# Soft-MoE softmaxes from logits in one orientation: shifted copies turned once, denominators from a ones column

## The diff under test

Logits are formed once, slots on the partitions. ScalarE writes each tile less its slot's maximum to SBUF ("shifted"); TensorE turns these copies block by block back into the same PSUM banks, where the tokens then lie on the partitions. The exponent of a turned tile gives the dispatch weights directly. For the mix, VectorE finds each token's maximum from the turned tile with the slots' maxima added back (spread as a row by transposes of a broadcast column); that maximum is again spread as a row, GpSimd subtracts it from the shifted copies, and ScalarE takes their exponent with the slot's maximum as bias. Neither set of weights is normalised: `zn` and `proc` have a column of ones behind their 128 columns, so the products give the sums as a 129th column. The slots product now gives slots on the partitions; VectorE divides, and TensorE turns the result for the up products. The diff, cut to the new functions and their order (the old loop and its functions are taken out in the same places; `logit_bank(b, n)` is bank 4b + n, `xqf` is `zn`, widened to 132 columns):

```diff
+            for b in range(B):
+                pool.wait_ge(slotmax_ready, JS * (b + 1))
+                pool.tensor_scalar(slotmax[:, 1, b, :], slotmax[:, 0, b, :], -1.0, 0.0, ALU.mult, ALU.add)\
+                    .then_inc(slotpos_ready, 1)
+                pool.wait_ge(shifted_ready, JS * (b + 1))
+                pool.wait_ge(mrow_ready, b + 1)
+                for j in range(JS):
+                    pool.tensor_tensor(combP[:, b, j, :], combP[:, b, j, :], mrow[:, b, :], ALU.subtract)\
+                        .then_inc(drop_ready, 1)
...
+            def shift(b, j):
+                act.wait_ge(slotmax_ready, JS * b + j + 1)
+                act.activation(combP[:, b, j, :], logit_bank(b, j), ACT.Identity,
+                               bias=slotmax[:, 0, b, j:j + 1]).then_inc(shifted_ready, 1)
+            def dispatch_weights(b):
+                act.wait_ge(flipped, b + 1)
+                for n, i in enumerate(BY_ACT):
+                    if n >= 2:
+                        act.wait_ge(tokmax_ready, TB * b + i + 1)
+                    act.activation(dispP[:, b, i, :], logit_bank(b, i), ACT.Exp).then_inc(disp_ready, 1)
+            def combine_weights(b):
+                act.wait_ge(slotpos_ready, b + 1)
+                for j in range(JS):
+                    act.wait_ge(drop_ready, JS * b + j + 1)
+                    act.activation(combP[:, b, j, :], combP[:, b, j, :], ACT.Exp, bias=slotmax[:, 1, b, j:j + 1])\
+                        .then_inc(comb_ready, 1)
+            def take_slots_hi(b):
+                act.wait_ge(slotT_ready, b + 1)
+                act.activation(slotsTh[:, b, :], bank(SLOTT_BANK[b]), ACT.Copy, scale=beta[:, 2:3])\
+                    .then_inc(slotsTh_ready, 1)
+            def rectified(b):
                 for k in range(KF):
                     n = KF * b + k
                     act.wait_ge(up_ready, n + 1)
+                    act.activation(hT[:, b, k, :], up_bank(n), ACT.Gelu).then_inc(hT_ready, 1)
+            for j in range(JS):
+                shift(0, j)
+            take_zn_hi(1)
+            dispatch_weights(0)
+            for j in range(JS):
+                shift(1, j)
+            take_slots_hi(0)
+            dispatch_weights(1)
+            combine_weights(0)
+            take_slots_hi(1)
+            rectified(0)
+            rectified(1)
+            combine_weights(1)
...
+            def slot_largest(b, j):
+                dve.wait_ge(logit_ready, JS * b + j + 1)
+                dve.tensor_reduce(slotmax[:, 0, b, j:j + 1], logit_bank(b, j), X, ALU.max, negate=True)\
+                    .then_inc(slotmax_ready, 1)
+            def take_nmrow(b):
+                dve.wait_ge(nmrow_turned, b + 1)
+                dve.tensor_copy(nmrow[:, b, :], bank(NMROW_BANK[b])).then_inc(nmrow_ready, 1)
+            def token_largest(b):
+                dve.wait_ge(flipped, b + 1)
+                dve.wait_ge(nmrow_ready, b + 1)
+                for i in range(TB):
+                    if i in BY_ACT[0:2]:
+                        dve.wait_ge(disp_ready, TB * b + BY_ACT.index(i) + 1)
+                    if TB * b + i >= 2:
+                        dve.wait_ge(tokmax_ready, TB * b + i - 1)
+                    dve.tensor_tensor_reduce(fold[:, i % 2, :], logit_bank(b, i), nmrow[:, b, :], 1.0, -3.0e38,
+                                             ALU.subtract, ALU.max, tokmax[:, b, i:i + 1]).then_inc(tokmax_ready, 1)
+            def take_mrow(b):
+                dve.wait_ge(mrow_turned, b + 1)
+                dve.tensor_copy(mrow[:, b, :], bank(MROW_BANK[b])).then_inc(mrow_ready, 1)
+            def normalise_slots(b):
                 dve.wait_ge(slots_ready, b + 1)
+                for j in range(JS):
+                    last = dve.reciprocal(slotrd[:, b, j:j + 1], slot_bank(b, j)[:, D:D + 1])
+                last.then_inc(slotrd_ready, 1)
+                dve.wait_ge(slotrd_ready, b + 1)
+                for j in range(JS):
+                    last = dve.tensor_scalar(slotn[:, b, j, :], slot_bank(b, j)[:, 0:D], slotrd[:, b, j:j + 1], None,
+                                             ALU.mult)
+                last.then_inc(slotn_ready, 1)
+            def take_slots_lo(b):
                 dve.wait_ge(slotsTh_ready, b + 1)
+                dve.scalar_tensor_tensor(slotsTl[:, b, :], bank(SLOTT_BANK[b]), beta[:, 2:3], slotsTh[:, b, :],
                                          ALU.mult, ALU.subtract).then_inc(slotsTl_ready, 1)
+            slot_largest(0, 0)
+            slot_largest(0, 1)
+            clip_norm(1)
+            slot_largest(0, 2)
+            slot_largest(0, 3)
+            normalise(1)
+            take_nmrow(0)
+            take_zn_lo(1)
+            token_largest(0)
+            take_mrow(0)
+            for j in range(JS):
+                slot_largest(1, j)
+            normalise_slots(0)
+            take_nmrow(1)
+            take_slots_lo(0)
+            token_largest(1)
+            take_mrow(1)
+            normalise_slots(1)
+            take_slots_lo(1)
             for b in range(B):
+                dve.wait_ge(down_ready, b + 1)
+                dve.tensor_copy(proc[:, b, :, 0:D], bank(DOWN_BANK[b]).rearrange("p (j d) -> p j d", j=JS))\
+                    .then_inc(proc_ready, 1)
+            for t in range(T):
+                dve.wait_ge(mix_ready, t + 1)
+                dve.reciprocal(tokrd[:, t:t + 1], mix_bank(t)[:, D:D + 1]).then_inc(tokrd_ready, 1)
+                dve.wait_ge(tokrd_ready, t + 1)
+                dve.scalar_tensor_tensor(res[:, t, :], mix_bank(t)[:, 0:D], tokrd[:, t:t + 1],
+                                         xn[:, t, :], ALU.mult, ALU.add).then_inc(res_ready, 1)
...
+            def logits(b, j):
                 pe.wait_ge(zTh_ready, b + 1)
                 pe.wait_ge(seT_halves, 2)
+                if b == 1 and j == NMROW_BANK[0] - 4:
+                    pe.wait_ge(nmrow_ready, 1)
+                o = P * j
+                mm(logit_bank(b, j), seTh[:, o:o + P], zTh[:, b, :], start=True, stop=False)
+                mm(logit_bank(b, j), seTl[:, o:o + P], zTh[:, b, :], start=False, stop=False)
+                pe.wait_ge(zTl_ready, b + 1)
+                mm(logit_bank(b, j), seTh[:, o:o + P], zTl[:, b, :], start=False, stop=True).then_inc(logit_ready, 1)
+            def flip(b, j):
+                pe.wait_ge(shifted_ready, JS * b + j + 1)
+                blocks = [(i, j) for i in range(j)] + [(j, n) for n in range(j + 1)]
+                for i, n in blocks:
+                    last = turn(logit_bank(b, i)[:, P * n:P * n + P], combP[:, b, n, P * i:P * i + P], ident[:, :])
+                if j == JS - 1:
+                    last.then_inc(flipped, 1)
+            def slot_row(b):
+                pe.wait_ge(slotmax_ready, JS * (b + 1))
+                for j in range(JS):
+                    last = turn(bank(NMROW_BANK[b])[:, P * j:P * j + P],
+                                slotmax[:, 0, b, j:j + 1].to_broadcast([P, P]), ident[:, :])
+                last.then_inc(nmrow_turned, 1)
+            def token_row(b):
+                pe.wait_ge(disp_ready, TB * (b + 1))
+                pe.wait_ge(tokmax_ready, TB * (b + 1))
+                for i in range(TB):
+                    last = turn(bank(MROW_BANK[b])[:, P * i:P * i + P],
+                                tokmax[:, b, i:i + 1].to_broadcast([P, P]), ident[:, :])
+                last.then_inc(mrow_turned, 1)
+            def slots(b):
+                pe.wait_ge(disp_ready, TB * (b + 1))
+                pe.wait_ge(tokmax_ready, TB * (b + 1))
+                for j in range(JS):
+                    for i in range(TB):
+                        last = mm(slot_bank(b, j), dispP[:, b, i, P * j:P * j + P], zn[:, TB * b + i, 0:D + 1],
+                                  start=(i == 0), stop=(i == TB - 1))
+                last.then_inc(slots_ready, 1)
+            def turn_slots(b):
+                pe.wait_ge(slotn_ready, b + 1)
+                for j in range(JS):
+                    last = turn(bank(SLOTT_BANK[b])[:, P * j:P * j + P], slotn[:, b, j, :], ident[:, :])
+                last.then_inc(slotT_ready, 1)
             def up1(b):
                 pe.wait_ge(slotsTl_ready, b + 1)
                 pe.wait_ge(v1_halves, 2)
                 for k in range(KF):
                     n = KF * b + k
+                    if n in (2, 4):
+                        pe.wait_ge(mrow_ready, n // 2)
+                    if n >= 6:
+                        pe.wait_ge(hT_ready, n - 5)
                     c = slice(P * k, P * k + P)
+                    mm(up_bank(n), v1h[:, c], slotsTh[:, b, :], start=True, stop=False)
+                    mm(up_bank(n), v1h[:, c], slotsTl[:, b, :], start=False, stop=False)
+                    mm(up_bank(n), v1l[:, c], slotsTh[:, b, :], start=False, stop=True).then_inc(up_ready, 1)
             def down1(b):
                 pe.wait_ge(hT_ready, KF * (b + 1))
                 for j in range(JS):
```

(170 more changed lines are left out.)

15 lines of the change are left out of this document (3 added, 12 removed).

## The program it belongs to

```python
x = x + bit_linear_conv_ffn(modulate(x, cond))            # first layer: 2 x 512 tokens of 128
x2 = routed_expert_ffn(x, token_ids, cond)                # 16 experts, capacity 64, gated
# second layer's soft mixture of experts on x2; 512 slots of 128
xn = rms_norm(x2, gamma_x)
se = rms_norm(slot_embeds, gamma_slot)
logits = einsum('bsd,etd->bset', xn, se)                  # per batch 512 tokens x 512 slots
dispatch = softmax(logits, axis=1)                        # over the tokens
slots = einsum('bsd,bset->betd', xn, dispatch)
h = gelu(slots @ w1, approximate=False)                   # 128 -> 512
processed = h @ w2                                        # 512 -> 128
combine = softmax(logits.reshape(b, s, e * t), axis=-1)   # over the slots
out = x + einsum('bnd,bsn->bsd', processed, combine)
```

## Baseline

| | us |
|---|---|
| time, median of three (lowest to highest) | 136.1 (134.32 to 136.32) |
| span of the profiled execution | 131.8 |
| TensorE busy in it | 109.5 (83%) |
| VectorE busy | 88.5 (67%) |
| ScalarE busy | 69.1 (52%) |
| GpSimd busy | 55.3 (42%) |

### One profiled run, no edit

One profiled execution on the slowest core, in us unless ns is written; L12 is line 12 of the kernel. 1 busy time (PEld: TensorE's weight loads), 2 busy tenths in 40 slices (PEclk: granted clock), 3 DMA queues, 4 the chain that ended last, 5 costly groups with the idle time before them and its releaser, 6 DMA issues.

```text
span 131.8 us, 2026 instructions
## 1 busy us (share of the span) xinstructions
PE 109.5 (83%) x704; PEld 88.8 (67%) x704; DVE 88.5 (67%) x227; ACT 69.1 (52%) x131; POOL 55.3 (42%) x40
## 2 busy tenths in 40 slices
PE   0893752499554989999997999999999999999991
PEld 0792531277333768779986876878766767899991
DVE  2388999998999978759964225999975764000331
ACT  3334463899875775243296011679956839801100
POOL 7020099999999999899910012040000000000000
PEclk9999777556999999999999999999999999999999
DMA  3939999400000000000000000000000000000022
GB/s 102 270 90 351 345 289 296 135 0 0 0 5 0 2 0 0 0 5 0 0 5 0 0 0 0 2 0 0 5 0 0 0 0 0 5 0 0 5 79 80
DMA packets 7981, 6.82 MB, mean 52 GB/s; under 512 B 786, under 2 KB 6692, under 8 KB 7972
## 3 DMA queue, kind: packets, MB, share of 16 engines
q1 hardware_dynamic: 7808, 6.63, 17.0%
q10 hardware_dynamic: 164, 0.07, 0.2%
HBM read 6.18 MB, written 0.52 MB: 51 GB/s over the span
## 4 chain that ended last, share of the span: by engine, by line
PE 60%; DVE 25%; ACT 8%; issue 3%; DMA 2%; ACTq 0%; DVEq 0%
PE ps L1368 5%; PE ps L1410 5%; PE ps L1397 5%; PE ps L1377 5%; PE ps L1219 3%; PE ps L1327 3%; PE ps L1349 3%; PE ps L1222 3%; PE ps L1328 3%; DVE xqf L787 2%; DVE stat L883 2%; DMA x_sb<-in_x_dram 2%; DVE xql L972 2%; PE ps L1082 2%; PE ps L1353 2%
## 5 line engine op out<-in xcount | busy, mean ns | idle before, releaser
L497 POOL TENSOR_SCALAR permT<-slotrow,slot_id 128x1024 fp32r<-128x1024 f32 x8 | 23.2, 2921 | 0.6 <-PE ps L1222 0.6
L1068 DVE SCALAR_TENSOR_TENSOR dispT<-ps,rowsum,xn 128x128 f32<-128x128 f32 x8 | 2.8, 351 | 15.8 <-PE ps L1410 15.8
L1051 DVE TENSOR_REDUCE rowsum<-ps 128x1 f32<-128x512 f32 x16 | 11.0, 688 | 3.2 <-PE ps L1356 2.2
L678 ACT ACTIVATE hsq<-ps,rowsum 128x512 f32<-128x512 f32 x16 | 11.1, 695 | 1.6 <-DVE rowsum L1051 1.4
L487 POOL TENSOR_SCALAR perm<-iota_s,route 128x1024 fp32r<-128x1024 f32 x4 | 11.6, 2907 | 0.0
L487 POOL TENSOR_SCALAR permT<-iota_s,route 128x1024 fp32r<-128x1024 f32 x4 | 11.3, 2834 | 0.0
L1368 PEld LDWEIGHTS ps<-ident,hsq 128*128 128x128 f32 x64 | 7.9, 141 | 3.8 <-issue 1.9
L503 POOL TENSOR_TENSOR stat<-stat,neghalf 128x2 f32<-128x2 f32 x4 | 2.8, 704 | 18.0 <-DVE stat L1006 18.0
L1183 PE MATMUL ps<-ident,hr 128*128 128x128 f32 x32 | 5.1, 283 | 5.6 <-ACT hr L584 5.5
L1368 PE MATMUL ps<-ident,hsq 128*128 128x128 f32 x64 | 9.6, 272 | 0.2 <-issue 0.2
L1183 PEld LDWEIGHTS ps<-ident,hr 128*128 128x128 f32 x32 | 3.4, 140 | 7.4 <-ACT hr L584 7.2
(11 more groups left out here) (214 smaller groups left out, 292.7 us busy)
## 6 DMA issues: line engine op xcount, KB each, us to landing
wkey<-in_L_cond_w_key_dram SPq DMA_DIRECT2D x1, 2048.0 KB, 8.7
x_sb<-in_x_dram SPq DMA_DIRECT2D x2, 256.0 KB, 3.3
w_sb<-in_L_ffn_w_dram SPq DMA_DIRECT2D x2, 256.0 KB, 4.0
v<-in_L_ffn_w_dram SPq DMA_DIRECT2D x2, 256.0 KB, 9.7
out_dram<-dispT SPq DMA_DIRECT2D x4, 128.0 KB, 2.2
se<-n_L_ffn_slot_embeds_dram SPq DMA_DIRECT2D x1, 256.0 KB, 2.9
w<-in_L_cond_weight_dram ACTq DMA_DIRECT2D x1, 64.0 KB, 2.7
wr<-in_L_cond_w_recept_dram SPq DMA_DIRECT2D x1, 64.0 KB, 2.6
```

The lines of the kernel that those rows point to most:

```text
L497: pool.tensor_scalar(permT[:, j, :], slotrow[:, :], slot_id[:, j:j + 1], None, ALU.is_equal)\
L678: act.activation(prob[:, u % PR, :], bank(u % 4), ACT.Exp, bias=rowsum[:, 0, u:u + 1], accum_out=rowsum[:, 1, u:u + 1]).then_inc(exp_ready, 1)
L1051: dve.tensor_reduce(rowsum[:, 0, u:u + 1], bank(u % 4), X, ALU.max, negate=True)\
```

## Measured

The edit cost 4.3% of the run time.

| | before | changed |
|---|---|---|
| time, median (lowest to highest), us | 136.08 (134.32 to 136.32) | 139.71 (139.25 to 141.1) |
| span of the profiled execution, us | 131.8 | 139.0 |
| first logits product starts, us | 81.69 | 84.72 |
| from there to the end of the last mix product, us | 47.45 | 51.48 |

The change made the kernel slower: the ratio is 1.0426 with a 95% interval of 1.0362 to 1.0489. The ratio compares undisturbed runs only, and for the kernel before those are its shorter ones, so it is larger than the quotient of the two medians (1.027): it stands for some 5.7 us, the medians for 3.6.

A forecast was written before the change was run, and what follows sets the result against it. TensorE was taken as the bound from the first logits product on; nearly 9 us of new waits against 6 us of saved work gave 138.6 us, range 134.5 to 143, with 0.47 for slower by over 2%.

The forecast's parts named there:

- The step that failed: Changed stage: gaps in TensorE's work can lower its granted clock; a quarter's chance, worth 2 to 4 us.
- The rows that it names: Profile windows cited for the clock standing at 0.50 after six microseconds with TensorE half idle.
- the two waits in its own list: TensorE after the second slots product: 3 us, then 1.7 us for that batch's high and low halves.
- The saved work: TensorE, soft mixture: 5.6 and 7.0 us removed, 6.2 and 0.4 us added, net -6.0 us.
- The prediction's list: TensorE's waits in the new serial chain per batch, with the last reciprocal nearly 9 us.
- the first batch's last transposes: TensorE's wait before the first batch's last flips, about 1 us.
- the second batch's turned tokens: TensorE's wait for the second batch's turned tokens, 1 us.
- the halves ahead of the two up products: TensorE's waits for the high and low halves, 1.7 us before each batch's up product.
- The wait for the token maxima ahead of the first slots product: TensorE's wait for the token maxima before the first slots, 1 us.
- The wait behind the second slots product: TensorE waits 3 us: a 0.7 us row copy precedes four reciprocals and four scalings on VectorE.
- Off the chain, as forecast: GpSimd's subtractions and the exponents of the mix lie beside the down products and shouldn't end last; no size given.

The follow-up runs named there:

- the second pair: Changed kernel as it is, 139.42 us (ratio 1.0425), timed beside the changed kernel with 27 identity transposes in TensorE's two waits, 136.25 us (ratio 1.0193).

## Review

### Why the prediction was too low

The forecast was 138.6 us, slower by some 2.5 us. Slower was right. The size was not: the medians stand 3.6 us apart, and the measured ratio of 1.043, some 5.7 us, is over twice the forecast 1.018. In the two profiled executions the span grew by 7.2 us: 2.7 from a fall of TensorE's clock, 1.4 from waits less saved work, 3.0 ahead of the changed stage and 0.1 behind it. The forecast had only the second of these, at 2.5. The 3.0 us are the largest in this pair, but their cause stays open (below).

**The largest cause that the runs show is the fall of TensorE's clock in the second batch's up product.** In the profiled pair the stretch from the first logits product to the end of the mix grew from 47.45 to 51.48 us. Filling TensorE's two waits ahead of that product with transposes that nobody reads, 16 and 11 of them, held the granted clock at 1.00; the up product fell from 5.48 to 3.06 us, the down product behind it from 7.36 to 7.14 us, and the stretch to 48.81 us (48.76 in a second profile of that kernel), with the waits and everything else in it unchanged. So 2.67 of the 4.03 us are the clock's. A second profile of the changed kernel had a shorter fall, worth 1.62 us by the same comparison. The times point the same way: the ratio to the kernel before was 1.0426 and 1.0425 as it is, 1.0238 and 1.0193 with the transposes. In the second pair 1.5 us of the difference lay ahead of the stage and is not the transposes' work.

The step that failed is the clock's. The prediction named it, saw in the early part of the kernel before that it drops behind stretches in which TensorE is half idle, gave it a quarter's chance at 2 to 4 us, and left it out of the likeliest time. (The rows that it names show 1.50 us busy from 12 to 15 us and the clock at 0.50 from 15 to 18 us; the other half of its "six microseconds", from 9 to 12 us with 1.37 us busy, is in the trace but not in its rows.) The size was right. The chance wasn't: the clock fell in both profiles of the changed kernel and in a third with only the row copy of the token maxima moved, after some 4 us in which TensorE was busy for a third of the time. The prediction had the two waits in its own list, 3 us for the second batch's scaled slots and 1.7 us for their halves, one directly after the other with only four transposes between, and did not put them together.

**The saved work was sized about 1 us too large.** Net 6.0 us off TensorE was forecast: 8 logits products and 64 transposes out, 56 transposes in. The changed kernel's stretch, with its length, the busy time of PE, PEld, DVE, ACT and POOL, the granted clock and what DMA did:

```profile
84.72:136.20 51.48, 45.06 (x313) 40.02 (x312) 25.16 (x70) 24.05 (x38) 11.66 (x12) 0.93 0.03 8
```

Less the 2.67 us of the clock that is 42.4 us of work, against 47.25 us before: 4.9 us saved. In the chain of waits most of the missing 1.1 us stands behind the waits: the first pass of a product took 0.50 instead of 0.23 us there, the four transposes of the scaled slots 0.67 instead of 0.45 us.

**The waits were sized some 3 us too large.** The prediction's list adds up to 9.4 us (it says nearly 9), and TensorE waited 6.4 us: 0.4 ahead of the first batch's last transposes, 0.7 for the second batch's turned tokens, 2.2 for its scaled slots, and 3.1 for the halves ahead of the two up products. The wait for the token maxima ahead of the first slots product, put at 1 us, hardly showed, since the second batch's logits products covered it. The wait behind the second slots product was 2.2 instead of 3 us: the four reciprocals took 0.28 us together, where a single one takes 0.15 us, and the four scalings 1.14 us, where four times 0.34 had been taken. So work and waits together cost 1.4 us (6.42 less the 0.20 of waits before, less 4.86 saved), where the list less the saving gives 3.4 and the forecast 2.5. This too-large term hid part of what was left out; that the forecast came as near as it did is in part luck.

**Off the chain, as forecast:** GpSimd's subtractions (about 5 us per batch) and the exponents of the mixing weights ended before the mix product needed them; the mix product of both batches took 7.16 us before and after.

**What is not settled.** The forecast had no term for what lies ahead of the first logits product, and 3.0 us of the 7.2 lie there. The two programs differ there by the widened tile and two memsets only, and the kernel before with the tile and the first of these took 134.32 us against 134.31. Two places in GpSimd's timeline hold 2.9 of the 3.0 us: it starts the routing later, and it waits longer for TensorE in the middle of it. The kernel before, then the changed kernel:

```profile
16.71 1.90 POOL L483 TENSOR_TENSOR diag<-ident,route 128x1024 fp32r<-128x1024 f32 x1 [9.17 <-DVE route L846]
54.78 11.66 POOL L497 TENSOR_SCALAR permT<-slotrow,slot_id 128x1024 fp32r<-128x1024 f32 x4 [0.62 <-PE ps L1222]
```

```profile
17.98 1.90 POOL L505 TENSOR_TENSOR diag<-ident,route 128x1024 fp32r<-128x1024 f32 x1 [10.31 <-DVE route L888]
57.67 11.69 POOL L519 TENSOR_SCALAR permT<-slotrow,slot_id 128x1024 fp32r<-128x1024 f32 x4 [2.22 <-PE ps L1291]
```

The kernel before with the tile and the first memset started the routing at 17.45 us and was no slower for it. The longer wait goes with TensorE's clock: in four of the six profiles with the new soft mixture the granted clock fell to 0.50 between 40 and 46 us, and there this wait was 2.2 to 2.4 us; in the other two, where it fell at 37 us or not at all, it was 0.2 us. In the changed kernel's first profile four transposes near 41 us took 1.11 us, in the kernel before 0.60 to 0.66 us. In the six profiles the first logits product started at 82.57 to 84.86 us, in the two with the old mixture at 81.69 and 82.48. With the clock of the changed stage held by transposes and the row copy moved the stretch was only 0.3 us longer than before, and the kernel was still 1.8% slower, so some of the loss sits ahead of the stage. Whether the change makes the clock fall there more often, or these executions had it by chance, was not tried.

### What to carry to other kernels

When a change takes work off the engine that is the bound and lengthens the chain of small handovers, add up the engine's waits that lie close together, not only their sum over the stage: two waits of 2.2 and 1.6 us with half a microsecond of work between cost 3.8 us as waits and then 1.6 to 2.7 us more in the product behind them. If the waits can't be filled with useful work, order the one engine that both a side job and the chain use so that the chain goes first; moving one row copy behind the scalings took 1.0 us off, since the transposes that feed the copy left the chain too. A softmax that no longer keeps TensorE busy between its steps would want another product to interleave, such as the other batch's; that was not run here.

### What the runs showed that was not expected

- One wait of about 1.5 us (ahead of the first up product) left the clock at 1.00 in every profile; the two waits together with four transposes between them were followed by 0.50 in all three profiles without added transposes, also where the first wait was 1.2 us.
- The same program fell for different times: the second up product took 5.48 us in one execution of the changed kernel and 4.60 us in another (115.55 to 120.15).
- Four transposes to spread a column into a row and the copy out cost 0.45 and 0.69 us; on the chain the two are 1.14 us, more than a logits product (0.70 us).
- GpSimd's subtraction of two 128x512 fp32 tiles took 1.28 us, and VectorE's subtraction with a folded maximum over the same size 0.69 us and a readout of 0.08 us.
- The granted clock of a profile is to be read beside the durations. In the kernel with the row copy moved and 21 transposes added it reads 1.00 over the whole execution, yet four fp32 transposes at 13.79 us took 1.12 us, where the same kind takes 0.66 at full rate. In the changed stage the two agree: 1.00 with passes of 0.23 us, 0.50 with 0.43.
